# An attention and expert block: PSUM copies moved from ScalarE to VectorE, the scaled q of five pieces on GpSimd, and new orders of work

**Trace summary.** How to read it: one execution, slowest core, us unless ns; L and a number is a source line. 1 busy time by engine, 2 the same in 40 slices (tenths; PEclk the granted TensorE clock), 3 DMA queues, 4 the chain that set the end, 5 groups by cost and what they waited for, 6 DMA issues and landing times.

```text
span 159.6 us, 2487 instructions
## 1 busy us (share of the span) xinstructions
PE 108.6 (68%) x628; PEld 83.1 (52%) x628; DVE 126.9 (80%) x543; ACT 121.4 (76%) x157; POOL 97.3 (61%) x195
## 2 busy tenths in 40 slices
PE   1396795899597796597857939986698438935410
PEld 1295574575256375435524824965697328833300
DVE  1478999987789797369587589975969999799993
ACT  4352579999999999999997999999999994312000
POOL 4367897569836318982599559507526392497840
PEclk9999999599999999999996999999999985796555
DMA  2999900000000000000000000000200002011244
GB/s 40 320 333 329 294 5 4 0 2 2 0 0 0 0 4 2 0 0 0 0 0 4 0 0 0 0 2 0 70 2 2 0 0 70 0 30 37 66 131 131
DMA packets 11358, 7.51 MB, mean 47 GB/s; under 512 B 848, under 2 KB 10704, under 8 KB 11344
## 3 DMA queue, kind: packets, MB, share of 16 engines
q1 hardware_dynamic: 10528, 7.02, 14.7%
q10 hardware_dynamic: 816, 0.33, 0.9%
HBM read 5.25 MB, written 2.10 MB: 46 GB/s over the span
## 4 chain that ended last, share of the span: by engine, by line
DVE 23%; ACT 15%; PE 9%; issue 8%; POOL 8%; DVEq 0%; ACTq 0%; POOLq 0%
PE xps L976 5%; DVE x L722 5%; ACT prob L497 4%; ACT prob L466 3%; ACT prob L492 2%; DVE zl L746 2%; POOL ms L334 2%; POOL hb L342 2%; ACT prob L484 2%; DVE prob L696 2%; PE score L962 2%; DVE xa L712 1%; POOL rs L296 1%; DVE ss L703 1%; DVE x L802 1%
## 5 line engine op out<-in xcount | busy, mean ns | idle before, releaser
L962 PE MATMUL score<-q_t,k_t 128*128 128x512 f32 (+1 forms) x80 | 33.0, 527 | 5.3 <-DVE prob L696 5.1
L976 PE MATMUL xps<-q_w,prob 128*128 128x128 f32 x240 | 30.3, 286 | 3.8 <-ACT prob L497 2.4
L976 PEld LDWEIGHTS xps<-q_w,prob 128*128 128x128 f32 x240 | 29.2, 201 | 5.9 <-ACT prob L497 3.0
L296 POOL TENSOR_TENSOR rs<-rs,minus_half 128x4 f32<-128x4 f32 (+1 forms) x30 | 27.9, 929 | 2.5
L696 DVE SCALAR_TENSOR_TENSOR prob<-prob,score 128x512 f32<-128x512 f32 (+1 forms) x24 | 20.1, 857 | 4.3 <-ACT prob L475 4.1
L334 POOL TENSOR_TENSOR ms<-ms,minus_half 128x4 f32<-128x4 f32 (+1 forms) x10 | 9.4, 940 | 18.1 <-DVE ms L678 18.1
L962 PEld LDWEIGHTS score<-q_t,k_t 128*128 128x128 f32 x80 | 13.3, 190 | 13.5 <-issue 10.6
L475 ACT ACTIVATE prob<-prob 128x512 f32<-128x512 f32 (+1 forms) x24 | 18.4, 769 | 0.8
L466 ACT ACTIVATE prob<-score 128x512 f32<-128x512 f32 (+1 forms) x24 | 17.5, 733 | 1.9 <-PE score L962 1.8
L497 ACT ACTIVATE prob<-prob 128x2048 f32<-128x2048 f32 (+1 forms) x10 | 15.6, 1564 | 0.1
L492 ACT ACTIVATE prob<-prob 128x2048 f32<-128x2048 f32 (+1 forms) x10 | 15.6, 1562 | 0.0
(11 more groups left out here) (151 smaller groups left out, 245.8 us busy)
## 6 DMA issues: line engine op xcount, KB each, us to landing
out_dram<-x SPq DMA_DIRECT2D x8, 256.0 KB, 2.2
xin<-in_x_dram SPq DMA_DIRECT2D x3, 512.0 KB, 7.8
xt<-in_x_t_dram SPq DMA_DIRECT2D x3, 512.0 KB, 7.6
xin<-in_x_dram SPq DMA_DIRECT2D x2, 128.0 KB, 4.8
k_sb<-in_k_weight_dram ACTq DMA_DIRECT2D x1, 256.0 KB, 5.2
xt<-in_x_t_dram SPq DMA_DIRECT2D x2, 128.0 KB, 5.0
xin<-in_x_dram SPq DMA_DIRECT2D x1, 256.0 KB, 5.3
xt<-in_x_t_dram SPq DMA_DIRECT2D x1, 256.0 KB, 5.5
```

The source lines that it names most:

```text
L296: pool.tensor_tensor(dst, dst, minus_half[:, 0:src.shape[1]], ALU.pow).then_inc(signal, 1)
L962: last = pe.matmul(score[:, i % 4, c * N:(c + 1) * N], k_t[:, k * P:(k + 1) * P], q_t[:, n % 2, 0:N], start=True, stop=True)
L976: last = pe.matmul(xbank(n)[:, j * H:(j + 1) * H], probs(n)[:, k * N + j * P:k * N + (j + 1) * P], q_w[:, k, :], start=(k == 0), stop=(k = ...
```

**Timings so far.**

| what | value |
|---|---|
| time, median of 2 runs | 162.61 us (161.35 to 163.86) |
| profiled execution, its time | 161.32 us |
| its span | 159.6 us |
| TensorE matmul busy | 108.6 us (68%) |
| VectorE busy | 126.9 us (80%) |
| ScalarE busy | 121.4 us (76%) |
| GpSimd busy | 97.3 us (61%) |
| mean granted clock of TensorE | 0.91 |

**Reference program.**

```python
# x: (4, 1024, 128); mod = silu(c) @ wmod -> sa, ca, ga, sb, cb, gb for each of 4 batches
# |ga| and |gb| are held at 0.25 or more, with their signs
h = layernorm(x) * (1 + ca) + sa
h = layernorm(h) * ln_weight + ln_bias
Q = l2_normalize(h); K = l2_normalize(k_weight)          # k_weight (512, 128)
s = clip(Q @ K.T, -1 + 1e-6, 1 - 1e-6)
B = (1 - arccos(s) / pi) ** 9
x = x + ga * (l2_normalize(B @ q_weight) + bias)          # the first half: x1

h = layernorm(x) * (1 + cb) + sb                          # 4096 tokens, 8 experts
probs = softmax(h @ Wg); best = argmax(probs)
place = running count of tokens with the same best
keep = place < 512                                       # capacity of an expert
y = (h @ We + be) * probs[best] * keep
out = x + gb * y
```

**Modification.** Four things change beside the names of slices.

- VectorE instead of ScalarE copies the transposed q of pieces 1 to 9 (`e1`), the transposed y of pieces 0 to 4 (`e2`), and `ga_b`, `weg`, `m2` and `wer` (`ga_copy`, `weg_copy`, `wer_rows`, `wer_copy`).
- GpSimd instead of VectorE scales q for pieces 2, 3, 4, 7 and 9 and makes `wide_ga`. VectorE makes x plus bias of piece 2, and both output quarters of routing group 2, which GpSimd made.
- x plus bias is written over `xin`, where it went to two buffers of its own. It then no longer waits for `x1` of the piece two before; it waits for the statistics of x.
- The first two blocks of `wmod` are loaded ahead of x, `k_weight` goes from ScalarE's queue to SyncE's, the rest of `wmod` is loaded earlier, and the lists of all engines are new. The output quarters leave in the order of `RESULTS`. There are five routing groups as before.

```diff
-ROUTES = ((0, 0, 8), (1, 0, 8), (2, 0, 8), (3, 0, 4), (3, 4, 4))
+ROUTES = ((0, 8), (8, 8), (16, 8), (24, 4), (28, 4))
+RESULTS = ((1, 0, 1), (1, 0, 0), (1, 1, 0), (0, 2, 1), (1, 1, 1), (0, 3, 0), (0, 4, 0), (0, 2, 0))
+POOL_Q = (2, 3, 4, 7, 9)
+DVE_XRES = (2,)
+DVE_Y = (0, 1, 2, 3, 4)
...
             sp.dma_start(c_sb[:, :], c_t).then_inc(c_in, 16)
+            sp.dma_start(wmod_sb[:, 0:2 * H], wmod[:, 0:2 * H]).then_inc(wmod_first_in, 16)
             x_load(0)
-            sp.dma_start(wmod_sb[:, 0:2 * H], wmod[:, 0:2 * H]).then_inc(wmod_first_in, 16)
             xt_load(0)
+            sp.dma_start(k_sb[:, :, :], k_weight.rearrange("(k p) h -> p k h", p=P)).then_inc(k_in, 16)
             x_load(1)
             xt_load(1)
+            sp.dma_start(wmod_sb[:, 2 * H:6 * H], wmod[:, 2 * H:6 * H]).then_inc(wmod_in, 16)
...
 # GpSimd
+            def hbeta(n):
+
+                nj = piece(n)[2]
+                pool.wait_ge(beta_ready, n + 1)
+                pool.wait_ge(h_ready, pairs_before(n + 1))
+                if n > 1:
+                    pool.wait_ge(q_turned, n - 1)
+                if changes(n, POOL_Q):
+                    pool.wait_ge(q_ready, n)
+                pool.tensor_tensor(hb[:, n % 2, 0:nj, 0:H - 1], hc[:, n % 2, 0:nj, 0:H - 1],
+                                   ms[:, 7, n, 0:nj].unsqueeze(2).to_broadcast([P, nj, H - 1]),
+                                   ALU.mult).then_inc(q_ready, 1)
...
             def p6(n):
...
+                pool.wait_ge(var1_ready, n + 1)
                 pool.wait_ge(ga_ready, b // 2 + 1)
-                if n > 1:
-                    pool.wait_ge(x1_ready, n - 1)
-                pool.tensor_tensor(xres[:, n % 2, 0:nj], xin[:, b, j0:j0 + nj, :],
+                if changes(n, DVE_XRES):
+                    pool.wait_ge(xres_ready, n)
+                pool.tensor_tensor(xin[:, span(n), :], xin[:, span(n), :],
                                    ga_b[:, b, 1:2, :].to_broadcast([P, nj, H]), ALU.add).then_inc(xres_ready, 1)
...
 # VectorE, all of it ScalarE's before
+            def ga_copy(i):
+                dve.wait_ge(ga_ps, i + 1)
+                dve.tensor_copy(ga_b[:, 2 * i:2 * i + 2, :, :],
+                                xps[:, :].rearrange("p (b g h) -> p b g h", b=2, h=H)).then_inc(ga_ready, 1)
...
+            def wer_rows():
+
+                dve.wait_ge(weg_ready, 1)
+                dve.wait_ge(wg_ready, 1)
+                for b in range(NB):
+                    last = dve.tensor_scalar(m2[:, b, :], weg[:, b, :], opcb[:, b:b + 1], None, ALU.mult)
+                last.then_inc(m2_ready, 1)
...
+            def e1(n):
+
+                nj = piece(n)[2]
+                dve.wait_ge(q_turned, n + 1)
+                if n > 1:
+                    dve.wait_ge(score_ready, units_before(n - 1))
+                dve.tensor_copy(q_t[:, n % 2, 0:nj * P], turn[:, 0:nj * P]).then_inc(q_evac, 1)
+
+            def e2(n):
...
+                dve.tensor_copy(y_t[:, n % 2, 0:nj * P], ybank(n)[:, 0:nj * P]).then_inc(y_evac, 1)
...
 # the end of VectorE's list
-            xr(9); ze(7, 1); xe(9); r1(3); xone(9); r2(2); rn(3); b3(9); r2(3); ze(8, 0); ze(9, 0); r1(4); res(3, 0)
-            r2(4); res(4, 0)
+            ze(7, 0); ze(7, 1); xr(9); r1(3); xone(9); r2(2); b3(9); res(2, 1); ze(8, 0); rn(2); ze(9, 0); rn(3)
+            r1(4); r2(3); r2(4); res(3, 0); res(4, 0); res(2, 0)
```

More of the change, by code:

```diff
@@ L35, in adaln_block @@
     HJ = J // 2
+    NT = NB * J
+    RT = max(nt for _, nt in ROUTES)
     KEYS = k_weight.shape[0]
@@ L128, in adaln_block @@
         xa = sb("xa", [P, 2, HJ, H])
-        xres = sb("xres", [P, 2, HJ, H])
-        x1 = sb("x1", [P, NB, J, H])
+        x1 = sb("x1", [P, NT, H])
         y_t = sb("y_t", [P, 2, HJ * P])
[L132 to L137, removed]
+        zl = sb("zl", [P, NT, W])
+        rt = sb("rt", [P, 4, NT, E])
+        rc = sb("rc", [P, 5, NT])
+        keep_gate = sb("keep_gate", [P, NT])
+        hot = sb("hot", [P, R, RT + 1, E], BF16)
+        pair = sb("pair", [P, R, RT, E], BF16)
         count = sb("count", [P, R, E])
@@ L199, in tiles, with span, route, quarter @@
             return bank[:, 0:nj * H].rearrange("p (j h) -> p j h", h=H)
+        def span(n):
+            b, j0, nj = PIECES[n]
+            return slice(b * J + j0, b * J + j0 + nj)
+        def route(q):
+            return slice(ROUTES[q][0], ROUTES[q][0] + ROUTES[q][1])
+        def quarter(q, h):
+            return slice(ROUTES[q][0] + h * HJ, ROUTES[q][0] + (h + 1) * HJ)
+        def changes(n, table):
+            return n > 0 and (n in table) != (n - 1 in table)
         def load(b, j0):
@@ L241, in _ @@
                 xt_load(i)
[L242 to L252, removed]
+            pool_made = dve_made = 0
+            for on_pool, q, h in RESULTS:
+                if on_pool:
+                    pool_made += 1
+                    sp.wait_ge(pool_res, pool_made)
+                else:
+                    dve_made += 1
+                    sp.wait_ge(dve_res, dve_made)
+                t = quarter(q, h)
+                sp.dma_start(out_rows[:, t, :], x1[:, t, :]).then_inc(out_done, 16)
+            sp.wait_ge(out_done, 16 * (pool_made + dve_made))
         @block.gpsimd
@@ L268, in constants @@
                 pool.memset(minus_half[:, :], -0.5).then_inc(pool_const, 1)
-                pool.memset(half[:, :], 0.5).then_inc(pool_const, 1)
                 pool.memset(ones_f[:, :], 1.0).then_inc(pool_const, 1)
-                pool.wait_ge(pool_const, 6)
+                pool.wait_ge(pool_const, 5)
                 pool.affine_select(out=centre, in_=centre, compare_op=ALU.not_equal, fill=1.0 - 1.0 / H,
@@ L344, in p2, with wide_gates @@
                 pool.tensor_tensor(beta, gamma, r2, ALU.mult).then_inc(beta_ready, 1)
+            def hbeta(n):
[9 more added lines that the diff above has]
+                                   ALU.mult).then_inc(q_ready, 1)
+            def wide_gates():
+                pool.wait_ge(gates_ready, 1)
+                pool.tensor_copy(wide_ga[:, :, :],
+                                 gates[:, 0, :].unsqueeze(2).to_broadcast([P, NB, P])).then_inc(ga_wide, 1)
             def p6(n):
@@ L366, in res @@
             def res(q, h):
-                b, j0, _ = ROUTES[q]
-                s = slice(j0 + h * HJ, j0 + (h + 1) * HJ)
+                t = quarter(q, h)
                 pool.wait_ge(gate_col_ready, q + 1)
[L371 to L379, removed]
+                link(pool.tensor_tensor(zl[:, t, 0:H], zl[:, t, 0:H],
+                                        keep_gate[:, t].unsqueeze(2).to_broadcast([P, HJ, H]), ALU.mult))
+                pool.tensor_tensor(x1[:, t, :], zl[:, t, 0:H], x1[:, t, :], ALU.add).then_inc(pool_res, 1)
+            constants(); ln_row_sq(); p1(0); bias_diag(); p1(1); k_root(); p2(0); p1(2); p2(1); wide_gates(); p1(3)
+            sb_wide(); wg_wide(); p2(2); hbeta(2); p1(4); p2(3); hbeta(3); p6(0); p1(5); p6(1); p2(4); hbeta(4); p6(3)
+            p1(6); p2(5); p1(7); p7(0); p2(6); p1(8); p2(7); p6(4); p6(5); p7(1); hbeta(7); p7(2); p1(9); p8(0); p2(8)
+            p7(3); p8(1); masks(); p8(2); p6(6); p6(7); p6(8); p8(3); p2(9); p7(4); hbeta(9); res(0, 1); p7(5); p8(4)
+            p6(9); res(0, 0); p7(6); p8(5); p7(7); p8(6); p7(8); p8(7); res(1, 0); p7(9); p8(8); p8(9); res(1, 1)
         @block.scalar
@@ L434, in gb_diag @@
                 last.then_inc(gb_ready, 1)
[L436 to L451, removed]
             def e1(n):
@@ L512, in e2 @@
                     act.wait_ge(z_ready, pairs_before(n - 1))
+                if n == U - 1 and changes(n, DVE_Y):
+                    act.wait_ge(y_evac, n)
                 act.activation(y_t[:, n % 2, 0:nj * P], ybank(n)[:, 0:nj * P], ACT.Copy).then_inc(y_evac, 1)
             def rx(q):
-                nj = ROUTES[q][2]
                 act.wait_ge(below_ready, q + 1)
-                act.activation(rt[:, 1, q, 0:nj], rt[:, 0, q, 0:nj], ACT.Exp).then_inc(exp_ready, 1)
-            silu_exponent(); rs_table(); m1_rows(0); sac_copy(0); m1_rows(1); m1_rows(2); w_copy(0); m1_rows(3)
@@ new lines, in _ @@
+            silu_exponent(); tmat(); m1_rows(0); sac_copy(0); m1_rows(1); w_copy(0); m1_rows(2); m1_rows(3); k_copy()
+            rs_table(); sac_copy(1); k_final(); e1(0); w_copy(1); gb_diag(); w_copy(2); w_copy(3); sq(0, 0, 2)
+            rsq(0, 0, 1); rsq(0, 1, 1); sq(1, 0, 1); sq(1, 1, 1); rsq(1, 0, 2); atan_table(); at(0); at(1)
+            log_table(); ln(0); ln(1); ex(0); ex(1); sq(2, 0, 2); rs_table(); rsq(2, 0, 1); rsq(2, 1, 1); sq(2, 2, 2)
+            rsq(2, 2, 1); sq(3, 0, 1); rsq(2, 3, 1); sq(3, 1, 1); rsq(3, 0, 2); sq(3, 2, 1); sq(3, 3, 1); rsq(3, 2, 2)
@@ new lines, in _ @@
+            atan_table(); at(2); at(3); log_table(); ln(2); xs(0); ex(2); ln(3); xs(1); ex(3); sq(4, 0, 2); rs_table()
+            rsq(4, 0, 1); sq(4, 2, 2); rsq(4, 1, 1); rsq(4, 2, 1); xs(2); sq(5, 0, 1); rsq(4, 3, 1); sq(5, 1, 1)
```

(125 more changed lines are left out.)

85 lines of the change are left out of this document (25 added, 60 removed).

**Forecast.** The prediction took ScalarE to bound the kernel from 20 to 130 us and VectorE to carry the end. It summed 162.6 - 5 (middle) - 0.5 (earlier weights) + 1 (stretching by GpSimd) to about 158.0 us, range 153 to 162.5.

**After the run.** Faster: a run takes 7.2% less time than it did.

The changed kernel takes 152.66 us (median of 11 runs, 149.9 to 153.04), the kernel before 163.97 us (10 runs, 161.35 to 165.19). The ratio is put at 0.928, with a 95% interval of 0.907 to 0.948; the medians give 0.931. The kernel is faster by 11.3 us between the medians, and each of its runs took less time than each run of the kernel before. The forecast was 158.0 with a range of 153 to 162.5.

What follows compares the result with a forecast made beforehand.

Steps and rivals of the forecast that it cites:

- the base of 162.6: Whole kernel: the time before the change, 162.6 us, from which the forecast subtracted its gains.
- ScalarE bounds the middle: Between 20 and 130 us: ScalarE is the bounding engine, busy for 106.4 of 110 us, VectorE for 89.5.
- 11 us leave ScalarE and 12 us come to VectorE: Middle: moved copies and small products take 11 us off ScalarE; copies and one x plus bias cost VectorE 12 us.
- the middle gains 5 us: From 20 to 130 us: the stretch should last about 105 instead of 110 us, 5 us gained.
- 7 us of waiting left: Middle: two equally loaded engines wait for each other, so some 7 us of idle stay.
- the delay by VectorE's queue: Middle: q copies queue behind waits for GpSimd's scaled q, scores come late, ScalarE idles; 165 us, slower by over 2%: 0.10.
- The sum: Whole forecast: 162.6 - 5 - 0.5 + 1 = about 158 us; in the middle ScalarE's work falls to 95.5 us.
- the early weights: Weights loaded earlier may give another half microsecond.
- the end is even: Tail from 130 us: two output quarters add 2.5 us to VectorE, less GpSimd interference gives 2 to 3 us back.
- VectorE's work grows by 10 us in all: VectorE: work in the middle grows from 89.5 to about 97 us, and two output quarters add 2.5 us in the tail.
- GpSimd's scaled q would cost 1 us of stretching: Middle: GpSimd's scaled q stretches some VectorE operations, priced at 1 us lost.

**Why the prediction was right in its direction and wrong in its size.**

It had said 158.0 us, 4.6 below the 162.6 known then, and 57% for faster by over 2%. The measured time is 152.66 us, 11.3 below the 163.97 of ten runs.

The main cause of the gain is that ScalarE, which bounds the long middle, is relieved of twenty PSUM copies and small products, in lists of work that let VectorE take them without holding TensorE's scores up as long. With these twenty put back on ScalarE and all else as changed, the kernel took 160.81 us, 8.15 more. A second, smaller cause lies at the end, where two output quarters moved off GpSimd are worth 2.4 us.

A point in the traces splits the span: ScalarE's last table load, at 128.3 us before and 122.2 after. The forecast of 4.6 us missed the measured 11.3 by 6.7 us. Of these, 1.7 lie ahead of the load (6.2 us gained, 4.5 forecast), 2.4 behind it (forecast even), and 2.7 are the distance of the median of before (164.0) from its traced execution (161.3); the base of 162.6 lies halfway between.

- **That ScalarE bounds the middle: right.** It was busy for 106.4 of the 110 us from 20 to 130 us, 97%. With the twenty copies back on it, ScalarE had 8.7 us more work between 20 us and its last table load than in the changed kernel, idled no more (5.8 us for 6.3), and reached that load 8.2 us later.
- **That 11 us leave ScalarE and 12 us come to VectorE: both somewhat too large.** The wide copies cost VectorE what was said, 682 to 688 ns each against 583 to 587 ns on ScalarE. But the records of operations that follow each other directly overlap by about 0.1 us. So ScalarE's busy time fell by 9.0 us, and VectorE's rose by 9.9 in the run that moved the copies alone.
- **That the middle gains 5 us, with 7 us of waiting left and the delay by VectorE's queue a remote danger: mis-sized, and priced without the lists.** The sum left ScalarE idle for 9.5 us of the middle (105 less 95.5), where it had idled 3.6. It idled 6.3 us up to its last table load. With 8.9 us less work this gives 6.2 us, for a sum of 4.5 (5 for the copies and 0.5 for the early weights, less 1 for GpSimd). The price of the copies hangs on the lists: moved alone, at places chosen in the old lists, they made the kernel slower, 169.46 us (by 3.1%). There the q copy of one piece came behind the norms of the next in VectorE's list, and ScalarE idled 2.9 us for the scores. So the danger named as the strongest way to end slower is real, and the new lists keep it out. Everything but the copies came to 160.8 us, the copies alone to 169.5, both together to 152.7.
- **That the end is even: the step that failed most.** From ScalarE's last table load to the end it was 31.3 us and is 28.8. The sum had set 2.5 us of added output work against 2 to 3 back. With the two quarters back on GpSimd alone, the kernel took 155.05 us and its end 31.2 us. VectorE's work in this stretch fell by 3.5 us, from 26.4 to 22.9, where 2.5 more were forecast. The eight added tiles took 0.27 us each, 2.2 in all. Against this, three steps of 32 elements gave back 2.8 us, where two had been looked at, and eight of the gated sums (the instructions that add a piece's scaled result to x plus bias) gave back 3.8 us: they had run beside GpSimd's output quarters and x plus bias. All 32 gated sums fell from 13.4 to 9.3 us. The trace before had it in plain sight, as a mean of 473 ns for an operation whose shortest takes 337. Smaller differences make up the rest of VectorE's 3.5 us.
- **That VectorE's work grows by 10 us in all: mis-sized by this.** The measured growth is 2.1 us, 126.9 to 129.0. Between 20 us and the last table load it grew by 4.8 us, where the sum had 7.5. Behind the load it fell, as said.
- **That GpSimd's scaled q would cost 1 us of stretching: not priced by any run of its own.** The trade as a whole was good, as with the five products back on VectorE the kernel took 154.85 us, 2.2 more. The Trainium skill, Perfetto Trace Analysis, Optimizing Scalar/DVE Operations, warns that work handed from VectorE to GpSimd might not help, because they share a read port of SBUF. Here it helped. Some stretching is there: two VectorE additions of 128x4, which take 0.22 us elsewhere, took 0.93 and 0.54 us and ended with GpSimd's products.
- **The base: 2.7 of the 6.7 us.** The two runs known then averaged 162.6 us, the traced execution took 161.3, and ten runs give 164.0. So 1.4 us come from the base itself, and 1.3 from reading the gains off a trace below it. A run with the old lists up to the last table load, in which TensorE's granted clock was 0.92 from 20 to 130 us instead of 0.97, reached the load at 132.1 us instead of 128.3, and ScalarE waited 5.9 us for scores instead of 1.8. The changed kernel had 0.96 in that stretch in an execution like its median. Whether the change itself keeps the clock up is not shown.

On what stretches what, the Trainium skill, SBUF — State Buffer, Who interferes with whom, states that a VectorE instruction with two inputs in SBUF contends with a GpSimd instruction that reads SBUF, and that one with at most one such input, outside the two-port modes, does not. The traces agree: with the two quarters back on GpSimd, a comparison of two SBUF tiles took 0.92 us beside it, and the reduction just ahead of it, with one input, 0.19 us. Whose instruction began first matters too: a step with two inputs that began together with GpSimd's addition kept 0.19 us. The two stretched additions of 128x4 above read one tile and one value per partition; which case of the rule they are no run here shows.

The order of ScalarE's last two pieces, which by the traces gained another 4.4 us there, is no cause: alone in the old kernel it left the time as it was (ratio 0.993, 0.982 to 1.004), and the end as long (31.2 us), because VectorE had its work queued until the end. Nor is x plus bias in place: with it undone the kernel took 152.9 us.

What stays open: how the 3 to 4 us that the kernel gains without the copies (160.8 us for 164.0 to 164.6) divide among the new lists, the earlier weights and the stretching before. No run put one list alone back, and the parts do not add up, as the copies show. The 8.15 and 2.2 us compare medians of four runs with the changed kernel's eleven, taken at other times; those of the scaled q spread from 153.5 to 156.0 us.

**What to carry to other kernels.**

When a bounding engine hands work to another, the receiver's place in line decides as much as its spare time: the same twenty moves cost 4.8 us in the old lists, at the places tried, and were worth 8.15 us in the new ones. Before counting a receiving engine full, compare its mean times with the shortest of the same shape; what lies between may be stretching that another place beside GpSimd gives back, as 4.1 us in one group here. At an end that one engine's queue sets, moving work onto that engine can still pay, if the helper it came from was blocking it.

**What the runs showed of the hardware.**

- A four-tile output quarter on GpSimd takes 1.04 + 1.27 us (two operations); VectorE makes four tiles at 0.27 us each, 1.1 us. With two such quarters put back on GpSimd the kernel lost 2.4 us, though VectorE's own list was shorter.
- The four steps of VectorE with two inputs that began inside a GpSimd operation of 1.03 to 1.32 us ended within 0.05 us of its end, whatever their size: 0.69 to 0.94 us for 128x4 to 128x32 elements, which take 0.16 to 0.19 us alone. One that began together with GpSimd's operation kept 0.19 us. The 1.04 us powers of 128x4 left the gated sums beside them at 0.34 us.
- A PSUM copy of 128x512 in fp32 took 583 to 587 ns on ScalarE and 682 to 688 ns on VectorE. Added to a busy list it cost about 0.1 us less, as direct followers overlap in the record.
- At the same lists, a granted clock of 0.92 instead of 0.97 from 20 to 130 us brought ScalarE's last table load 3.8 us later, and its waits for TensorE's scores grew from 1.8 to 5.9 us.
